# A gated delta-rule layer: eight rounds of a head written out, and another order of the round's steps

## The chip, the cores and the metric

The kernel runs on one core of one Trainium2 chip. The metric is device time of one execution in microseconds (us), smaller is better. TensorE is called PE below (its weight loads PEld), VectorE DVE, ScalarE ACT, GpSimd POOL and the sync engine SP.

## The reference, cut to what matters

The input x has 4 sequences of 1024 tokens with 256 features. It is layer-normalised; a recurrent attention layer and a feed-forward layer both read the result, and the output is x + s * silu(f). Nearly all the time goes to the recurrent layer, s:

```python
qkv = x @ W_qkv.T; z = x @ W_z.T
beta = sigmoid(x @ W_b.T); decay = exp(-softplus(x @ W_a.T + dt_bias) * exp(A_log))
qkv = causal_conv(qkv, conv_w)            # 4 taps, per channel
q, kk: 16 heads of 128; v: 32 heads of 128 (two for each q/k head); kk = kk / norm(kk)
def step(state, inp):                     # over the 1024 tokens of a sequence
    Sk = einsum('bhi,bhipj->bhpj', k_t, state)
    delta = (v_t - Sk) * b_t
    state = state * d_t + einsum('bhi,bhpj->bhipj', k_t, delta)
    return state, einsum('bhi,bhipj->bhpj', q_t, state)
y = (rmsnorm(out, norm_w) * silu(z)) @ W_out.T
```

## The kernel before, in words

The program has four stages: normalisation and rates, feed-forward, `attention`, and `combine`. The first two take the first 840 us or so and the last one the final 60; everything between is `attention`.

`attention` works head by head (16 heads, each with two value heads), and within a head span by span (8 spans of 512 tokens, two to a sequence). A span of one head is a stage, and there are 128. A span holds 4 chunks of 128 tokens. Inside a chunk the recurrence is solved as a triangular system: its inverse is built by doubling blocks, in 12 steps that the code calls levels, `("lv", 0)` to `("lv", 11)`. Levels 0 to 7 are 64 tiny 32x32 matmuls each on PE (lines 872 and 876, as the profile counts them), level 8 has 32 (line 880), level 9 has 48, levels 10 and 11 have 16 of 64x64 each. Between two levels stands a small piece of work on DVE or ACT: an even level's result is masked by DVE (line 1191), an odd level's is copied by ACT (line 1064) and transposed by DVE (line 1196).

Between chunks the state is handed on, in three steps a chunk, `b1`, `b2` and `b3`:
- `b1`: PE multiplies the state by keys and queries (line 952); DVE makes `rhs` (line 1227) and ACT makes `o_in` (line 1089).
- `b2`: PE applies the inverse to `rhs` (line 961); ACT copies the result to `delta` (line 1095).
- `b3`: PE makes the state's increment (line 970) and the output's inner part (line 973); DVE updates `state` (line 1242) and adds up `o` (line 1247), which the next chunk's `b1` waits for; ACT sums squares of `o`.

Around these stand: `proj` (projection of one of K, Q, V0, V1, six matmuls, evicted by ACT), `tap` (one convolution tap on DVE), `ktr`, `kback`, `vtr` (transposes on PE; ACT evicts `vtr` and `kback`, and DVE `ktr`), `kk` (PE makes key and query products; DVE multiplies by the decay), `qk` (DVE only), `compact` (DVE cuts out the blocks from which level 0 starts), `place` (POOL spreads the result of level 7), `on` (POOL and DVE normalise `o`), `oT` (PE transposes `o`, DVE gates it by `sz` into `og`, line 1258), `y` (PE output projection, DVE adds to `yacc`), `z` (PE gate projection, ACT tanh, DVE `sz`, line 1216), `load`, `stats`, `wo` (DMAs on SP), and `split`/`zsplit` (weights of the next head, once a head).

The order of all this is one hand-written list, `round_steps()`. Each entry is a step and the number of stages by which it runs ahead. A round walks the list once, so it mixes work of up to four stages, and every engine takes its own part of each step in the order of the list: there is no scheduler, and an engine whose next instruction waits holds up everything that stands behind it. Waits compare a semaphore with a count; in a loop the count is a register.

`run` (in `attention`) lays out the rounds: some incomplete ones ahead, then a loop over the 16 heads. In the kernel before, the first four rounds of a head are an inner loop of two passes with two rounds each (`LOOPED = 4`), and the other four are written out. At each end of a pass every engine branches back.

Of the kernel before, what the change touches and what calls it, by code (L numbers as in the profile page):

```python
# [25 lines left out]
BATCH, SEQ = 4, 1024  # L26
# [5 lines left out]
SPAN = 512  # L32
# [4 lines left out]
HEAD_STAGES = SPANS  # L37
# [14 lines left out]
NSTAT = 5  # L52
K_, Q_, V0_, V1_ = range(4)
BEFORE = 2
LOOPED = 4
ORDER = [K_, V0_, V1_, Q_]
NTH = [ORDER.index(x) for x in range(4)]

# [1 line left out]
def round_steps():  # L60


    return [
        (("z",), 0), (("qk", 1), 1), (("zsplit",), 1), (("lv", 11), 0), (("split", 0), 3), (("b1", 0), 0),
        (("lv", 0), 1), (("split", 2), 3), (("tap", V1_, 2), 1), (("load",), 2), (("b2", 0), 0), (("tap", K_, 1), 2),
        (("lv", 1), 1), (("b3", 0), 0), (("lv", 2), 1), (("b1", 1), 0), (("lv", 3), 1), (("tap", V0_, 2), 2),
        (("b2", 1), 0), (("exp", 1), 2), (("lv", 4), 1), (("b3", 1), 0), (("tap", K_, 0), 2), (("tap", V1_, 1), 1),
        (("lv", 5), 1), (("b1", 2), 0), (("decay",), 2), (("place",), 1), (("lv", 6), 1), (("tap", V1_, 0), 1),
        (("split", 1), 2), (("stats",), 2), (("split", 3), 2), (("b2", 2), 0), (("tap", V0_, 1), 2), (("lv", 7), 1),
        (("b3", 2), 0), (("lv", 8), 1), (("b1", 3), 0), (("tap", V0_, 0), 2), (("ktr",), 2), (("b2", 3), 0),  # L70
        (("vtr", 1), 1), (("proj", V1_), 2), (("kdec",), 1), (("b3", 3), 0), (("proj", Q_), 2), (("lv", 9), 1),
        (("tap", Q_, 2), 2), (("on",), 0), (("proj", K_), 3), (("kback",), 2), (("tap", Q_, 1), 2),
        (("tap", Q_, 0), 2), (("exp", 0), 2), (("proj", V0_), 3), (("lv", 10), 1), (("oT",), 0), (("kk", 0), 2),
        (("qk", 0), 2), (("kk", 1), 2), (("tap", K_, 2), 3), (("y",), 0), (("wo",), 1), (("vtr", 0), 2),
        (("compact",), 2),
    ]


# [461 lines left out]
def attention(nc, w_kqv, w_z, conv_w, norm_w, w_out, masks, ident_c, xhi, xlo, yacc, g_dram, st_dram):  # L540
# [5 lines left out]
    with ExitStack() as ctx:  # L546
# [15 lines left out]
        wo = sb("wo", [P, VPH, PAR, P])  # L562
# [12 lines left out]
        decay = sb("decay", [P, UNITS, P + 4])  # L575
        off = sb("off", [P, UNITS, P])
        qk = [sb(f"qk{f}", [P, UNITS, P]) for f in range(2)]
# [101 lines left out]
        def run(eng, do, head_start):  # L679

            reach = max(ahead for _, ahead in STEPS)

            def go(base, made, i, tok, r, head):
                for s, ahead in STEPS:
                    at = Index(eng, base, i + ahead, made)
                    t = tok(i + ahead)
                    first = r is not None and r + ahead == HEAD_STAGES
                    if s[0] in ("split", "zsplit", "wo"):
                        if first:
                            do(s, at, 0, t, head, first)  # L690
                        continue
                    do(s, at, (i + ahead) % 2, t, head, first)

            def fixed(b):
                for s, ahead in STEPS:
                    if b + ahead >= 0:
                        at = Index(eng, b + ahead, 0, {})
                        first = b + ahead == 0
                        if s[0] in ("split", "zsplit", "wo") and not first:
                            continue  # L700
                        do(s, at, (b + ahead) % 2, (b + ahead) * SPAN, None, first)

            for b in range(-reach, 0):
                fixed(b)
            with eng.Fori(0, HEADS) as h:
                head_start(h)
                with eng.Fori(0, LOOPED // 2) as pair:
                    base = eng.snap(h * HEAD_STAGES + pair * 2)
                    tok = eng.snap(pair * SEQ)
                    made = {}  # L710
                    for i in range(2):
                        go(base, made, i, lambda n: tok + n * SPAN, None, h)
                base = eng.snap(h * HEAD_STAGES + LOOPED)
                made = {}
                for i in range(HEAD_STAGES - LOOPED):
                    go(base, made, i, lambda n: (LOOPED + n) % HEAD_STAGES * SPAN, LOOPED + i, h)

        with nc.Block() as block:
            @block.sync
# [116 lines left out]
            def _(pe):  # L836
# [59 lines left out]
                def do(s, at, f, tok, h, first):  # L896
# [36 lines left out]
                    elif s[0] == "lv":  # L933
                        level(s[1], f, at)
                    elif s[0] == "z":
                        if f == 0 and at.shift == 0:
                            wait(pe, zlo_done, pe.snap(h + 1))
                        for p in range(VPH):
                            wait(pe, y_done[p], at.done(1))
# [14 lines left out]
                    elif s[0] == "b2":  # L954
                        c = s[1]
                        if c == 0:
                            wait(pe, lv_free[U6], at.done())
                        wait(pe, rhs_done[c], at.done())
                        wait(pe, oin_done[c], at.done())
                        for p in range(VPH):  # L960
                            mm = pe.matmul(SC[1][:, (2 + p) * P:(3 + p) * P], inv[f][:, 2 * c + p, :], rhs[:, p, :],  # L961
                                           start=True, stop=True)
                        mm.then_inc(dl_full, 1)
                    elif s[0] == "b3":
                        c = s[1]
                        if c == 0:
                            wait(pe, kdec_done, at.done())
                        wait(pe, delta_done[c], at.done())
                        for p in range(VPH):
                            pe.matmul(SC[0][:, p * P:(p + 1) * P], kdec[:, c, p, :], delta[:, p, :],  # L970
                                      start=True, stop=True)
                        for p in range(VPH):
                            mm = pe.matmul(SC[0][:, (2 + p) * P:(3 + p) * P], qk[f][:, 2 * c + p, :], delta[:, p, :],  # L973
                                           start=True, stop=True)
                        mm.then_inc(so_full[c], 1)
                    elif s[0] == "oT":
                        wait(pe, on_done, at.done())
                        for p in range(VPH):
                            for c in range(CPS):
                                mm = pe.transpose(SC[p][:, c * P:(c + 1) * P], o[:, 2 * c + p, :], ident[:])  # L980
                        mm.then_inc(oT_full, 1)
                    elif s[0] == "y":
                        if f == 0 and at.shift == 0:
                            wait(pe, wo_in, pe.snap(h * 16 + 16))
                        wait(pe, og_done, at.done())
                        for par in range(PAR):
                            for p in range(VPH):
                                mm = pe.matmul(SC[par][:], wo[:, p, par, :], og[:, p, :], start=p == 0, stop=p == 1)  # L988
                            mm.then_inc(y_full[par], 1)
# [385 lines left out]
```

## Time and profile before

| | |
|---|---|
| median of 3 runs | 6553.19 us (6547.25 to 6564.54) |
| profiled execution | 6541.71 us |
| its span, first to last instruction | 6539.9 us |
| mean granted clock of PE | 0.946 |
| PE busy | 85% of the span |
| DVE busy | 66% |
| ACT busy | 46% |
| POOL busy | 20% |

The profile is of one execution. A row of the waits names an engine and the line at which it sat idle, who ended the wait, the total in us, how often, and the longest. "issue" stands for idle time in which the engine waited for nothing that the profile shows. A row of the timeline gives start, duration, engine, line, operation, output and inputs, the number of instructions merged, and the idle time ahead of it with what ended it. Matmuls overlap in the pipeline, so what a step costs PE is the distance from its start to the next step's start and not the duration in its row.

### The profile page before, as it was taken

The page shows a single profiled execution, that of the slowest core. Times are in us where ns is not written, and L with a number is a line of the kernel's source. Part 1 is how long each engine was busy: PE and PEld are TensorE (multiplying, and loading weights), DVE is VectorE, ACT ScalarE, POOL GpSimd, SP SyncE. Part 2 cuts the span into 40 slices and gives each one's busy share as a digit, 9 for nine tenths or more (in the row PEclk, how much of TensorE's full clock was granted, in tenths as well). Part 3 has the DMA queues.
Part 4 walks back from the last instruction along what each step waited for, and adds up shares of the span by engine and source line. Part 5 has one row for each costly group of instructions (what it writes and reads, how often), then busy time and mean ns, then how long its engine had stood idle before and what let it go on. Part 6 is the DMA issues. An engine that isn't in the chain of part 4 may idle for free. (4 is left out here: it accounts for less than half of the span.)

```text
span 6539.9 us, 238815 instructions
## 1 busy us (share of the span) xinstructions
PE 5586.1 (85%) x100940; PEld 4338.6 (66%) x100940; DVE 4336.8 (66%) x8496; ACT 3021.1 (46%) x9393; POOL 1277.7 (20%) x1047
## 2 busy tenths in 40 slices
PE   4399978889888888898989888888888898888885
PEld 1278756667666666676767666666666676666664
DVE  6633356766676767676767677666767676667675
ACT  2133345454544545454445544444445454545443
POOL 0000022222212222222222221222222222212221
PEclk7699989999999999999999999999999999999998
DMA  1100010000000000000000000000000000000002
GB/s 45 43 10 6 6 32 16 23 16 19 16 23 16 19 16 16 23 13 23 16 23 13 22 16 23 16 19 16 23 13 16 23 16 20 16 23 14 22 16 87
DMA packets 198556, 135.70 MB, mean 21 GB/s; under 512 B 46656, under 2 KB 180544, under 8 KB 197056
## 3 DMA queue, kind: packets, MB, share of 16 engines
q1 hardware_dynamic: 195328, 116.01, 6.8%
q8 instruction: 839, 13.75, 0.8%
q10 hardware_dynamic: 2176, 4.19, 0.2%
q14 instruction: 213, 1.74, 0.1%
HBM read 108.63 MB, written 11.53 MB: 18 GB/s over the span
## 5 line engine op out<-in xcount | busy, mean ns | idle before, releaser
L1143 DVE SCALAR_TENSOR_TENSOR conv<-raw,cw,conv 128x512 f32<-128x512 f32 x1168 | 886.0, 785 | 4.5 <-ACT conv L1033 4.2
L952 PE MATMUL SC<-state,kq 128*128 128x256 f32 x2048 | 636.8, 437 | 167.6 <-DVE sz L1216 91.2
L797 POOL TENSOR_SCALAR_AFFINE_SELECT decay<-decay 128x1024 f32<-128x1024 f32 x130 | 142.0, 1093 | 2757.4 <-DMA decay<-g_rows 2757.4
L1106 ACT ACTIVATE o_squares<-o 128x128 f32<-128x128 f32 x1024 | 308.3, 301 | 788.1 <-DVE o L1247 788.1
L872 PE MATMUL LV<-t_c,off_c 32*32 32x32 f32 x33024 | 453.4, 197 | 228.9 <-issue 221.5
L872 PEld LDWEIGHTS LV<-t_c,off_c 32*32 32x32 f32 x33024 | 368.2, 109 | 334.4 <-issue 297.5
L811 POOL TENSOR_TENSOR inv<-u_c,where 128x1024 f32<-128x1024 f32 x129 | 303.0, 2349 | 1318.8 <-DVE u_c L1196 1318.8
L1089 ACT ACTIVATE o_in<-SC,st 128x128 f32<-128x128 f32 x1024 | 319.7, 363 | 510.1 <-PE SC L952 510.1
L952 PEld LDWEIGHTS SC<-state,kq 128*128 128x128 f32 x2048 | 376.9, 205 | 254.9 <-DVE sz L1216 108.8
L876 PE MATMUL LV<-w_c,u_c 32*32 32x32 f32 x33024 | 424.2, 199 | 69.6 <-issue 67.0
L876 PEld LDWEIGHTS LV<-w_c,u_c 32*32 32x32 f32 x33024 | 359.2, 111 | 177.7 <-issue 132.4
L849 PE MATMUL PJ<-xhi,w_hi 128*128 128x512 f32 (+1 forms) x1044 | 459.6, 440 | 19.3 <-DVE w_lo L1128 19.3
L1143 DVE SCALAR_TENSOR_TENSOR kq<-raw,cw,kq 128x512 f32<-128x512 f32 x390 | 292.3, 750 | 276.0 <-ACT kq L1033 271.3
L988 PE MATMUL SC<-o,wo 128*128 128x512 f32 x1024 | 472.3, 604 | 0.0
L961 PE MATMUL SC<-rhs,inv 128*128 128x128 f32 x2048 | 379.0, 311 | 87.3 <-ACT o_in L1089 61.0
L1242 DVE SCALAR_TENSOR_TENSOR state<-state,st,SC 128x128 f32<-128x128 f32 x1024 | 309.8, 344 | 173.8 <-PE SC L973 168.3
L1191 DVE TENSOR_TENSOR w_c<-LV,mask 128x256 f32<-128x256 f32 x516 | 218.2, 423 | 310.7 <-PE LV L872 308.4
L849 PE MATMUL PJ<-xhi,w_lo 128*128 128x512 f32 (+1 forms) x1044 | 413.1, 396 | 0.0
L849 PE MATMUL PJ<-xlo,w_hi 128*128 128x512 f32 (+1 forms) x1044 | 411.3, 394 | 0.0
L1196 DVE STREAM_TRANSPOSE u_c<-t_c 128x256 f32<-128x256 f32 x516 | 228.5, 443 | 244.2 <-ACT t_c L1064 241.5
L961 PEld LDWEIGHTS SC<-rhs,inv 128*128 128x128 f32 x2048 | 288.1, 203 | 145.9 <-DVE rhs L1227 76.7
L1227 DVE SCALAR_TENSOR_TENSOR rhs<-SC,st,val 128x128 f32<-128x128 f32 x1024 | 306.1, 340 | 104.0 <-PE SC L952 100.4
(168 smaller groups left out, 12704.9 us busy)
## 6 DMA issues: line engine op xcount, KB each, us to landing
decay<-g_rows SPq DMA_DIRECT2D x260, 256.0 KB, 4.3
w_raw<-in_w_kqv SPq DMA_DIRECT2D x17, 512.0 KB, 4.4
z_raw<-in_w_z SPq DMA_DIRECT2D x17, 256.0 KB, 4.3
wo<-in_w_out SPq DMA_DIRECT2D x17, 256.0 KB, 2.6
ffn_gate<-fg SPq DMA_DIRECT2D x8, 512.0 KB, 3.1
xb<-in_xT SPq DMA_DIRECT2D x8, 512.0 KB, 4.4
gb<-ffn_gate SPq DMA_DIRECT2D x8, 512.0 KB, 5.9
out<-gb ACTq DMA_DIRECT2D x8, 512.0 KB, 6.2
```

Of the source, the lines that this page charges most:

```text
L811: pool.tensor_tensor(inv[f][:].rearrange("q u (k t) -> q u k t", k=BLKS), bc(u_c[:], 2, [P, UNITS, BLKS, BLK]), bc(where[:], 1, [P, UNITS, ...
L849: mm = pe.matmul(bank[:], w[:, par, x, :], src[:, par, at], start=n == 0, stop=n == 5)
L872: mm = pe.matmul(to[blk, u, :], off_c[blk, u, :], t_c[blk, u, :], start=True, stop=True)
L876: mm = pe.matmul(to[blk, u, :], u_c[blk, u, :], w_c[blk, u, :], start=True, stop=True)
L952: pe.matmul(SC[k][:, 0:2 * P], kq[f][:, c, k, :], state[:].rearrange("q p j -> q (p j)"), start=True, stop=True).then_inc(full, 1)
L961: mm = pe.matmul(SC[1][:, (2 + p) * P:(3 + p) * P], inv[f][:, 2 * c + p, :], rhs[:, p, :], start=True, stop=True)
L988: mm = pe.matmul(SC[par][:], wo[:, p, par, :], og[:, p, :], start=p == 0, stop=p == 1)
L1089: ins = act.activation(o_in[:, p, :], SC[1][:, p * P:(p + 1) * P], ACT.Identity, scale=st[f][:, EG, 2 * c + p:2 * c + p + 1])
L1106: ins = act.activation(o_squares[:, p, :], o[:, 2 * c + p, :], ACT.Square, accum_out=osq[:, 2 * c + p:2 * c + p + 1])
L1143: dve.scalar_tensor_tensor(out=conv_out(f, x), in0=frm, scalar=cw[:, x, tap:tap + 1], in1=conv_out(f, x), op0=ALU.mult, op1=ALU.add)\
L1227: ins = dve.scalar_tensor_tensor(out=rhs[:, p, :], in0=SC[0][:, p * P:(p + 1) * P], scalar=st[f][:, NEGEGP, 2 * c + p:2 * c + p + 1], in1= ...
L1242: ins = dve.scalar_tensor_tensor(out=state[:, p, :], in0=state[:, p, :], scalar=st[f][:, EGC, 2 * c + p:2 * c + p + 1], in1=SC[0][:, p * P ...
```

## The change

The constant `LOOPED` and the inner loop go: all eight rounds of a head are written out in pairs, and only the loop over the heads is left. `first`, which marks the round in which a step starts a new head, is worked out by `(r + ahead) % HEAD_STAGES == 0` for every step; so PE's waits for the next head's `z` weights and for `wo` are made once a head and not at every pair of the loop. Token offsets become constants.

The list of steps gets a new order. What each step does is unchanged, and so are the matmuls, their shapes and the buffers. Five steps change their distance ahead: `("split", 0)` 3 to 4, `("qk", 0)` 2 to 1, `("vtr", 0)` 2 to 1, `("proj", V0_)` 3 to 2, `("tap", K_, 2)` 3 to 2, and `("tap", V1_, 2)` goes from 1 to 2. PE's part of the list, in order:

```
before: z lv11 b1.0 lv0 b2.0 lv1 b3.0 lv2 b1.1 lv3 b2.1 lv4 b3.1 lv5 b1.2 lv6 b2.2 lv7 b3.2 lv8 b1.3
        ktr b2.3 vtr1 projV1 b3.3 projQ lv9 projK kback projV0 lv10 oT kk0 kk1 y vtr0
after:  z lv11 lv0 b1.0 lv1 b2.0 vtr0 b3.0 lv2 b1.1 lv3 b2.1 projV0 b3.1 lv4 b1.2 lv5 b2.2 vtr1 b3.2
        lv6 b1.3 lv7 b2.3 b3.3 projV1 lv8 ktr projQ lv9 projK oT lv10 kback y kk0 kk1
```

```diff
-LOOPED = 4
...
-        (("z",), 0), (("qk", 1), 1), (("zsplit",), 1), (("lv", 11), 0), (("split", 0), 3), (("b1", 0), 0),
-        (("lv", 0), 1), (("split", 2), 3), (("tap", V1_, 2), 1), (("load",), 2), (("b2", 0), 0), (("tap", K_, 1), 2),
-        (("lv", 1), 1), (("b3", 0), 0), (("lv", 2), 1), (("b1", 1), 0), (("lv", 3), 1), (("tap", V0_, 2), 2),
-        (("b2", 1), 0), (("exp", 1), 2), (("lv", 4), 1), (("b3", 1), 0), (("tap", K_, 0), 2), (("tap", V1_, 1), 1),
-        (("lv", 5), 1), (("b1", 2), 0), (("decay",), 2), (("place",), 1), (("lv", 6), 1), (("tap", V1_, 0), 1),
-        (("split", 1), 2), (("stats",), 2), (("split", 3), 2), (("b2", 2), 0), (("tap", V0_, 1), 2), (("lv", 7), 1),
-        (("b3", 2), 0), (("lv", 8), 1), (("b1", 3), 0), (("tap", V0_, 0), 2), (("ktr",), 2), (("b2", 3), 0),
-        (("vtr", 1), 1), (("proj", V1_), 2), (("kdec",), 1), (("b3", 3), 0), (("proj", Q_), 2), (("lv", 9), 1),
-        (("tap", Q_, 2), 2), (("on",), 0), (("proj", K_), 3), (("kback",), 2), (("tap", Q_, 1), 2),
-        (("tap", Q_, 0), 2), (("exp", 0), 2), (("proj", V0_), 3), (("lv", 10), 1), (("oT",), 0), (("kk", 0), 2),
-        (("qk", 0), 2), (("kk", 1), 2), (("tap", K_, 2), 3), (("y",), 0), (("wo",), 1), (("vtr", 0), 2),
-        (("compact",), 2),
+        (("z",), 0), (("split", 1), 2), (("lv", 11), 0), (("tap", V0_, 0), 1), (("lv", 0), 1), (("b1", 0), 0),
+        (("qk", 0), 1), (("lv", 1), 1), (("b2", 0), 0), (("vtr", 0), 1), (("b3", 0), 0), (("tap", V1_, 1), 1),
+        (("lv", 2), 1), (("b1", 1), 0), (("load",), 2), (("split", 3), 2), (("tap", K_, 2), 2), (("tap", K_, 1), 2),
+        (("lv", 3), 1), (("zsplit",), 1), (("qk", 1), 1), (("b2", 1), 0), (("proj", V0_), 2), (("b3", 1), 0),
+        (("decay",), 2), (("lv", 4), 1), (("tap", K_, 0), 2), (("b1", 2), 0), (("tap", V1_, 0), 1), (("lv", 5), 1),
+        (("b2", 2), 0), (("vtr", 1), 1), (("tap", V0_, 2), 2), (("b3", 2), 0), (("lv", 6), 1), (("tap", V0_, 1), 2),
+        (("b1", 3), 0), (("lv", 7), 1), (("place",), 1), (("b2", 3), 0), (("b3", 3), 0), (("proj", V1_), 2),
+        (("lv", 8), 1), (("stats",), 2), (("on",), 0), (("ktr",), 2), (("proj", Q_), 2), (("lv", 9), 1),
+        (("kdec",), 1), (("proj", K_), 3), (("oT",), 0), (("tap", Q_, 2), 2), (("tap", Q_, 1), 2), (("lv", 10), 1),
+        (("split", 2), 3), (("tap", Q_, 0), 2), (("kback",), 2), (("tap", V1_, 2), 2), (("y",), 0), (("wo",), 1),
+        (("split", 0), 4), (("exp", 0), 2), (("kk", 0), 2), (("exp", 1), 2), (("kk", 1), 2), (("compact",), 2),
...
-                    first = r is not None and r + ahead == HEAD_STAGES
+                    first = (r + ahead) % HEAD_STAGES == 0
...
-                with eng.Fori(0, LOOPED // 2) as pair:
-                    base = eng.snap(h * HEAD_STAGES + pair * 2)
-                    tok = eng.snap(pair * SEQ)
+                for r in range(0, HEAD_STAGES, 2):
+                    base = eng.snap(h * HEAD_STAGES + r)
                     made = {}
                     for i in range(2):
-                        go(base, made, i, lambda n: tok + n * SPAN, None, h)
-                base = eng.snap(h * HEAD_STAGES + LOOPED)
-                made = {}
-                for i in range(HEAD_STAGES - LOOPED):
-                    go(base, made, i, lambda n: (LOOPED + n) % HEAD_STAGES * SPAN, LOOPED + i, h)
+                        go(base, made, i, lambda n: (r + n) % HEAD_STAGES * SPAN, r + i, h)
...
-                        if f == 0 and at.shift == 0:
+                        if first:
                             wait(pe, zlo_done, pe.snap(h + 1))
...
-                        if f == 0 and at.shift == 0:
+                        if first:
                             wait(pe, wo_in, pe.snap(h * 16 + 16))
```

## Rows read from the trace of the kernel before

**Rows 1.** The page: its head, busy times, and the queue that brings instructions.

```profile
span 6539.9 us, 238815 instructions
...
PE 5586.1 (85%) x100940; PEld 4338.6 (66%) x100940; DVE 4336.8 (66%) x8496; ACT 3021.1 (46%) x9393; POOL 1277.7 (20%) x1047
...
q8 instruction: 839, 13.75, 0.8%
```

**Rows 2.** Windows: length; busy PE, PEld, DVE, ACT, POOL; PE's clock; DMA.

```profile
2985.08:3161.66 176.58, 156.02 (x3056) 121.67 (x3057) 118.32 (x243) 83.73 (x273) 39.76 (x32) 0.95 0.07 20
3161.66:3330.59 168.93, 153.02 (x3060) 118.82 (x3058) 125.30 (x255) 88.36 (x288) 38.76 (x32) 0.98 0.07 16
889.40:6476.20 5586.80, 4948.38 (x97792) 3849.92 (x97792) 3893.12 (x7953) 2762.64 (x8976) 1254.69 (x1024) 0.96 0.07 18
```

**Rows 3.** Waits of PE in attention (889.4 to 6476.2 us).

```profile
PE LV L872 <- issue: 218.6, 197, 4.0
PE SC L952 <- DVE sz L1216: 91.2, 128, 3.5
PE SC L952 <- DVE o L1247: 74.0, 212, 0.4
PE LV L876 <- issue: 67.0, 61, 1.6
PE SC L961 <- ACT o_in L1089: 61.0, 188, 0.4
PE LV L880 <- issue: 51.7, 59, 1.6
PE SC L849 <- issue: 43.0, 31, 1.7
```

**Rows 4.** Timeline of PE: b1 at a head's start; z at the inner loop's second pass.

```profile
2991.06 1.76 PE L952 MATMUL SC<-state,kq 128*128 128x256 f32 x4 [1.92 <-DVE sz L1216]
...
3075.04 0.49 PE L849 MATMUL SC<-xhi,z_hi 128*128 x1 [1.32 <-issue]
```

**Rows 5.** Timeline of PE: one chunk's steps from b1 to a level that halts midway.

```profile
3034.66 1.13 PE L952 MATMUL SC<-state,kq 128*128 128x256 f32 x4 [0.36 <-DVE sz L1216]
3035.72 0.75 PE L872 MATMUL LV<-t_c,off_c 32*32 32x32 f32 x64
3036.73 0.68 PE L961 MATMUL SC<-rhs,inv 128*128 128x128 f32 x4 [0.26 <-ACT o_in L1089]
3037.34 0.75 PE L876 MATMUL LV<-w_c,u_c 32*32 32x32 f32 x64
3038.02 0.71 PE L970 MATMUL SC<-delta,kdec 128*128 128x128 f32 x4
...
3041.72 0.26 PE L872 MATMUL LV<-t_c,off_c 32*32 32x32 f32 x6 [1.91 <-issue]
```

**Rows 6.** Timeline of ACT: o_in and delta of the same chunk.

```profile
3035.96 0.62 ACT L1089 ACTIVATE o_in<-SC,st 128x128 f32<-128x128 f32 x2 [1.04 <-PE SC L952]
3037.45 0.38 ACT L1095 ACTIVATE delta<-SC 128x256 f32<-128x256 f32 x1 [0.86 <-PE SC L961]
```

**Rows 7.** Timeline of PE at the round's end: vtr, lv10, oT, kk, y.

```profile
3057.59 0.60 PE L921 MATMUL TP<-ident,conv 128*128 128x128 f32 x4
3057.95 0.48 PE L849 MATMUL PJ<-xhi,w_hi 128*128 x1
...
3065.84 1.14 PE L889 MATMUL LV<-t_half,off 64*64 64x64 f32 x16
3066.92 1.09 PE L980 MATMUL SC<-ident,o 128*128 128x128 f32 x8
3067.84 1.89 PE L930 MATMUL TP<-kq 128*128 128x256 f32 x8
3069.58 3.70 PE L988 MATMUL SC<-o,wo 128*128 128x512 f32 x8
```

**Rows 8.** Timeline of DVE: the gating of o after oT.

```profile
3068.12 1.41 DVE L1258 SCALAR_TENSOR_TENSOR o<-SC,nw,sz 128x512 f32<-128x512 f32 x2
```

## The prediction

> **What bounds the kernel now.** I read the page first, then the windows, then PE's own waits, then the timeline of one round. The page gives 6539.9 us of span, with PE busy 85% and DVE 66% [rows 1]: PE is the engine to follow. The window over attention is 5586.80 us for 128 rounds, 43.65 us each; PE is busy 4948.38 us of it (38.66 a round), so it idles 638 us, 4.99 us a round [rows 2]. No engine's work is changed, so that idle time, and what the clock gives back, is all that the change can win. The granted clock there is 0.96, so PE spends about 8% of the time at its lower level (1.2 GHz) and the rest at 2.4.
>
> PE's waits split the idle time [rows 3]. Divided by 128:
> - inside levels, put down to "issue": 218.6 + 67.0 + 51.7 = 337.3 us, 2.64 a round. The timeline shows what it is: a level stops in the middle, after 58 of its 64 matmuls, for 1.91 us and resumes by itself [rows 5]. No semaphore stands inside a level, so PE lacks instructions. The queue that brings them carried 839 packets of 13.75 MB, 16.4 KB each [rows 1]; for PE's 201,880 matmuls and weight loads that is about one packet for 240 instructions, some 6.5 a round;
> - `b1` waits for `sz` of DVE: 91.2 us, 128 times;
> - `b1` waits for `o`: 74.0 us; `b2` waits for `o_in`: 61.0 us;
> - `z` by "issue", 31 times, 43.0 us: 1.39 each. It is the first work after a branch back, of the inner loop's second pass [rows 4] or of the head loop.
>
> **What the levels' distance is worth.** Not one wait of PE for DVE's masked or ACT's copied level shows among PE's waits [rows 3]; each level starts right behind the step before it [rows 5]. Moving the levels apart therefore takes away no wait of that kind: 0 us. It counts only in what it puts between other steps, and in how much work PE has queued when instructions run short.
>
> **The sum, part by part.** It is made against the profiled execution's 6541.7 us, which is 0.2% under the median of 6553.2.
>
> 1. The branch of the inner loop goes, once a head: 16 x 1.39 = -22 us. The head's own branch stays. The registers, the constant offsets and the two waits a head that go are left at nothing: PE issues them while it works off queued matmuls, and their price without that cover is inside term 5's range.
>
> 2. `sz`. `z`'s result goes to ACT, then DVE, then `b1`, with only `lv11` between on PE. An ordinary round waits 0.36 [rows 5], the first of a head more (1.92 in one) [rows 4]. If 112 rounds take 0.35, 39 us, the 16 first ones have the other 52 us. `lv0` now stands before `b1` as well and costs PE 0.68 (a level's distance from start to start: 3038.02 - 3037.34) [rows 5]. That covers 0.35 whole and 0.68 of the long ones: 39 + 11 = -50 us. DVE must have finished `compact` by then. The new list puts it behind `kk`, `kk` behind `y`; I count its end about 3 us into the next round, ahead of `lv0` at 4. Ends: -50 and 0.
>
> 3. `b2` to `b3`. `b3` needs `delta`. In the chunk shown `b2` starts at 3036.73, ACT starts `delta` at 3037.45 and takes 0.38, so 3037.83 [rows 5, 6]; the hand-over to PE I estimate at 0.12, that from `o_in`'s end (3036.58) to `b2`'s start (3036.70 to 3036.73). So `b3` can't start before 1.22 after `b2`. Before, a level or `vtr1` and a projection lay between in all four chunks: 0.61 + 0.68 = 1.29 or more, no wait. Now chunk 1 has `projV0` between, chunks 0 and 2 have only a `vtr` (0.36, from 3057.59 to 3057.95 [rows 7]), and chunk 3 has nothing. The waits are 1.22 - 0.61 - 0.36 = 0.25 twice and 0.61 once: 1.11 a round, +142 us. Fetch halts don't hide these, as no level lies in the gap. Some of it comes back, since PE's queue fills during such a wait; ends +142 and +90. I take +125.
>
> 4. `oT` to `y`. DVE starts gating at 3068.12, 1.20 after `oT` began (3066.92), and takes 1.41 [rows 7, 8]; `y` began at 3069.58, 2.66 after `oT`, with `kk` (1.74) between. Now `lv10` (1.08) and `kback` (four transposes like `vtr`, 0.36) are between: 0.92 + 1.08 + 0.36 = 2.36. Wait 0.30, +38 us. Ends: 0 (if DVE starts earlier) and +50.
>
> 5. Where the instruction packets end. In the head shown the looped half took 176.58 us and the written-out half 168.93 [rows 2], with the same steps. Taking off the `sz` wait (1.92) and the inner branch (1.32) [rows 4] from the first and a head branch (1.39) from the second leaves 173.3 against 167.5: 5.8 us a head that neither branch explains. A packet's end returns to the same step in both passes of the loop, and where that is a level PE halts twice. With eight different rounds the places are spread. 16 x 5.8 = 93 us is one end, 0 the other; the written-out half is one draw of four rounds, so I take half, -45.
>
> 6. Cover. A halt shows less when PE has long matmuls queued. `lv4` now follows a projection and a `b3`, `lv8` a projection, `lv2` and `lv6` have a `vtr` more in front. That reaches only halts in the first part of a level: the one shown, at matmul 58, keeps nearly all [rows 5]. I take a third to two fifths off the 337 us, -130. Half of that comes back, because a halt before `b1` or `b2` hides waits for `o` or `o_in`, and these reappear: +65. Net -65. Ends: -170 (all halts gone, half given back) and 0; a bad draw of places is +80, estimated from the 5.8 us a head of term 5.
>
> 7. Clock: busy time was 156.02 in the half at 0.95 and 153.02 in that at 0.98 [rows 2]. About a seventh fewer idle stretches give an estimated -15, ends -40 and +20.
>
> The levels' order on POOL, DVE and ACT: `place` now shares POOL with `on` ahead of `ktr` and `kdec`, in about 3 us less room before `oT`; by my count `on` still ends half a us before `oT` begins. `load` waits on SP for `qk1`, now about 14 us into a round; what is queued behind it on SP (`stats`, `wo`) is wanted a round later, and the decay rows are wanted 20 us later. `split` of K moves to another round but is once a head. Each is 0, at the price of its lateness if the cover is gone.
>
> Sum: -22 - 50 + 125 + 38 - 45 - 65 - 15 = -34 us. Against the median, 6553 - 34 = 6519 us. The fetch terms are the least sure and lean to the gain, the hand-over terms are the surest.
>
> **Where rule and trace part.** The levels halt in the middle for want of instructions [rows 5]. The Trainium skill's page "Runtime: NRT & Kernel Launch", section "Instruction fetch mechanics", says that crossing from one block of instructions to the next is mostly hidden since issue is slower than the refill; by it terms 5 and 6 would be 0. The trace disagrees: 337 us of such halts. The same section says that a taken branch outside the fetched window stalls and that full unrolling is to be preferred; the trace agrees, with 1.39 us for PE. If only that rule and the hand-over waits counted, the rival "slower" below is the outcome.
>
> **The rivals.**
> - *Forecast*: small gains in fetching outweigh the new waits by a little. -20 to -110 us. Chance 0.42.
> - *Fetching gains much more*: every round becomes like the written-out half and cover takes half the rest. -93 for term 5, -110 for term 6, clock -40, others as above (+91): about -150, 6400 us. For it: 337 us are there to win. Against: a halt near a level's end can't be covered. Chance 0.15.
> - *They cancel*, or the new order leaves PE the same idle time in other places: 6553 +- 20. Chance 0.18.
> - *Slower: the state's hand-over.* Terms 3 and 4 come in full at `b3` and `y` (142 + 38), less 72 for terms 1 and 2, and halts stay as they are: +108, 6661; with half of term 5 and a little cover, +60. It decides once the halts shrink by less than about a sixth. For it: the missing cover in chunks 0, 2 and 3 is plain in the list. Chance 0.25.
>
> The range reaches from 6400 to 6625, all but the outer parts of the second and fourth. About 20 us, 0.3%, is what a measurement tells from no change. Faster by more: 0.42 x 0.9 + 0.15 = 0.53; within: 0.04 + 0.18 = 0.22; slower: 0.25.
>
> **What would show it.** Term 1: `z` by "issue" only 15 or 16 times. Term 2: `b1` hardly waits for `sz` outside the heads' starts. Term 3: a new row, `b3` (L970) waiting for `delta`, three times a round and above 100 us. Term 4: `y` waiting for `o` of L1258, 0.3 each. Terms 5 and 6: the "issue" rows of the levels falling from 337 to about 180 to 220. Wrong would be: `lv0` late for `compact`, `oT` late for `on`, or instruction halts that grow.

## The result, and the profile after

The changed kernel takes 6172.83 us (median of 4 runs, 6163.25 to 6178.73), the kernel before 6557.68 us beside it: ratio 0.9413, 95% interval 0.9394 to 0.9432. That is 385 us less. The forecast was 6519 us with a range from 6400 to 6625: the sign was right, the size was missed by a factor of eleven and the range did not hold it.

The page of the changed kernel, its head and busy times, then the window over attention (length; busy PE, PEld, DVE, ACT, POOL; granted clock; DMA):

```profile
span 6173.0 us, 237122 instructions
...
PE 5457.5 (88%) x100930; PEld 4203.0 (68%) x100930; DVE 4261.5 (69%) x8494; ACT 3071.2 (50%) x9389; POOL 1339.6 (22%) x1047
```

```profile
887.83:6109.10 5221.27, 4818.50 (x97794) 3715.22 (x97792) 3817.90 (x7952) 2814.43 (x8976) 1317.47 (x1024) 1.00 0.08 19
```

Against [rows 2], attention shrank from 5586.8 to 5221.3 us, so nearly all of the span's 367 us lies there. PE's idle time fell from 638.4 to 402.8 us (-236), and its busy time from 4948.4 to 4818.5 us (-130) for the same matmuls: the granted clock rose from 0.96 to 1.00. By the trace's clock records attention spent 392 us at 1.2 GHz before and 46 us now. A round takes 40.8 us in place of 43.65.

PE's waits in attention, to be laid beside [rows 3] (all line numbers are 7 lower than before):

```profile
PE SC L945 <- DVE o L1240: 120.8, 355, 0.3
PE SC L963 <- ACT delta L1088: 60.6, 128, 0.5
PE SC L842 <- issue: 51.0, 30, 2.2
PE SC L945 <- DVE sz L1209: 26.9, 65, 0.6
PE SC L954 <- ACT o_in L1082: 25.0, 97, 0.3
PE LV L869 <- issue: 22.8, 53, 1.1
PE LV L865 <- issue: 16.0, 23, 1.9
PE SC L981 <- DVE o L1251: 5.4, 28, 0.5
```

The halts inside levels ("LV ... issue") are the largest difference: 337.3 us before, 22.8 + 16.0 = 38.8 us now. Everything else moves by tens: `sz` 91.2 to 26.9, `o` 74.0 to 120.8, `o_in` 61.0 to 25.0, `z` by issue 43.0 to 51.0, and the new wait of `b3` for `delta`, 60.6.

The timeline of PE in the first two chunks of a round:

```profile
2935.11 0.75 PE L869 MATMUL LV<-w_c,u_c 32*32 32x32 f32 x64
2936.12 0.68 PE L954 MATMUL SC<-rhs,inv 128*128 128x128 f32 x4 [0.26 <-ACT o_in L1082]
2936.64 0.60 PE L914 MATMUL TP<-ident,conv 128*128 128x128 f32 x4
2937.37 0.68 PE L963 MATMUL SC<-delta,kdec 128*128 128x128 f32 x4
2937.89 0.61 PE L966 MATMUL SC<-delta,qk 128*128 128x128 f32 x4
2938.43 0.75 PE L865 MATMUL LV<-t_c,off_c 32*32 32x32 f32 x64
2939.53 1.13 PE L945 MATMUL SC<-state,kq 128*128 128x256 f32 x4 [0.35 <-DVE o L1240]
```

Level 2 (2938.43) runs through; the level in [rows 5] stopped after 58 matmuls for 1.91 us. Ahead of it stand sixteen matmuls of `b2`, `vtr` and `b3` that take 2.3 us (2936.12 to 2938.43), where before there were 64 tiny ones, 0.7 us, and `b3`.

Three readings of the trace's records, of which the profile prints no row, say how such a halt comes about.

First, where. Counted in the order of issue from the start of a head, all 44 halts above 0.3 us in levels 0 to 8 of the changed kernel lie at the same place of a block of 256 instructions (remainder 244 or 245), and 256 instructions are one packet. So it is in the kernel before, with two such places, since the inner loop's second pass runs the same code again. In all twelve kernels below, too, there is one such place, or two with the inner loop. PE halts that long in these levels only where a packet ends.

Second, when. In the kernel before, these halts (270 in attention) ended 2.2 to 2.8 us (5th to 95th percentile, median 2.38) after a packet on the instruction queue had started; in the changed kernel the 44 and 15 more inside `z` have nearly the same median, 2.40. These 2.4 us are not the length of the stop: in 141 of the 270, PE's sequencer (the part that hands instructions to the array) still completed a record of its own more than 0.3 us after the packet's start. What decides when a packet starts stays open.

Third, the semaphore record that the sequencer leaves in front of each level shows how far it is ahead of the array. The lead is the time from that record's end to the level's first matmul. The array goes on until the work that the sequencer has handed over is used up, so a lead hides that much of a stop. Medians of the lead, in us:

| in front of level | 1 | 2 | 3 | 4 | 5 | 6 | 7 | 8 |
|---|---|---|---|---|---|---|---|---|
| before | 0.36 | 0.50 | 0.69 | 0.22 | 0.46 | 0.06 | 0.15 | 0.50 |
| changed | 0.08 | 0.98 | 0.06 | 1.66 | 0.69 | 1.02 | 0.69 | 2.30 |

So the theory to be tested, A: the new order hides the packets' ends, because fewer and longer instructions stand in front of levels 2, 4, 6 and 8, and the sequencer gets ahead there. The first rival, B: the eight written-out rounds put the packets' ends in harmless places.

### The profile page after: what moved, and what is told of

It is laid out like the page before. It is cut to its first block and busy times, and to the rows that moved or that the text cites. A ratio compares the mean times of both kernels' runs of the same rounds, so it can differ in the third digit from the quotient of the medians.

```text
span 6173.0 us, 237122 instructions
## 1 busy us (share of the span) xinstructions
PE 5457.5 (88%) x100930; PEld 4203.0 (68%) x100930; DVE 4261.5 (69%) x8494; ACT 3071.2 (50%) x9389; POOL 1339.6 (22%) x1047
## 5 line engine op out<-in xcount | busy, mean ns | idle before, releaser
L945 PE MATMUL SC<-state,kq 128*128 128x256 f32 x2048 | 581.9, 407 | 154.4 <-DVE o L1240 120.8
L945 PEld LDWEIGHTS SC<-state,kq 128*128 128x128 f32 x2048 | 348.3, 190 | 235.8 <-DVE o L1240 161.4
L1074 ACT ACTIVATE sz<-SC 128x512 f32<-128x512 f32 x256 | 152.9, 597 | 657.3 <-PE SC L842 657.3
L842 PE MATMUL PJ<-xhi,w_hi 128*128 128x512 f32 x1042 | 460.5, 442 | 20.9 <-DVE w_lo L1121 20.9
L869 PE MATMUL LV<-w_c,u_c 32*32 32x32 f32 x33024 | 400.2, 194 | 25.3 <-issue 22.8
L963 PE MATMUL SC<-delta,kdec 128*128 128x128 f32 x2048 | 348.3, 293 | 81.6 <-ACT delta L1088 60.6
L865 PE MATMUL LV<-t_c,off_c 32*32 32x32 f32 x33024 | 398.0, 194 | 19.9 <-issue 16.0
L842 PE MATMUL PJ<-xlo,w_hi 128*128 128x512 f32 x1042 | 413.0, 396 | 0.0
L842 PE MATMUL PJ<-xhi,w_lo 128*128 128x512 f32 x1042 | 412.9, 396 | 0.0
L963 PEld LDWEIGHTS SC<-delta,kdec 128*128 128x128 f32 x2048 | 277.7, 190 | 173.5 <-ACT delta L1088 120.2
L865 PEld LDWEIGHTS LV<-t_c,off_c 32*32 32x32 f32 x33024 | 337.5, 105 | 81.9 <-issue 20.9
L804 POOL TENSOR_TENSOR inv<-u_c,where 128x1024 f32<-128x1024 f32 x129 | 307.0, 2380 | 358.8 <-DVE u_c L1189 332.2
```

The costliest lines, as they stand in the source:

```text
L804: pool.tensor_tensor(inv[f][:].rearrange("q u (k t) -> q u k t", k=BLKS), bc(u_c[:], 2, [P, UNITS, BLKS, BLK]), bc(where[:], 1, [P, UNITS, ...
L842: mm = pe.matmul(bank[:], w[:, par, x, :], src[:, par, at], start=n == 0, stop=n == 5)
L865: mm = pe.matmul(to[blk, u, :], off_c[blk, u, :], t_c[blk, u, :], start=True, stop=True)
L869: mm = pe.matmul(to[blk, u, :], u_c[blk, u, :], w_c[blk, u, :], start=True, stop=True)
L945: pe.matmul(SC[k][:, 0:2 * P], kq[f][:, c, k, :], state[:].rearrange("q p j -> q (p j)"), start=True, stop=True).then_inc(full, 1)
```

## The experiments

All fourteen kernels, with the ratio to the kernel before on the same chip, the idle time inside levels over all of attention, and the mean granted clock of the whole execution:

| kernel | ratio | 95% interval | halts in levels, us | clock |
|---|---|---|---|---|
| before | 1 | | 337 | 0.946 |
| changed | 0.9413 | 0.9394 to 0.9432 | 39 | 0.971 |
| 1 old order, written out | 1.0048 | 1.0028 to 1.0069 | 309 | 0.939 |
| 2 new order, looped | 0.9588 | 0.9568 to 0.9608 | 28 | 0.962 |
| 3 changed, padded by 128 | 0.9492 | 0.9472 to 0.9511 | 64 | 0.970 |
| 4 before, padded by 128 | 1.0047 | 1.0031 to 1.0062 | 318 | 0.943 |
| 5 levels 2, 4, 6 back | 1.0016 | 1.0000 to 1.0032 | 229 | 0.951 |
| 6 no lead at 2, 4, 6 | 0.9675 | 0.9655 to 0.9695 | 126 | 0.959 |
| 7 changed, padded by 32 | 0.9362 | 0.9342 to 0.9382 | 17 | 0.973 |
| 8 ktr between b2 and b3 | 0.9387 | 0.9362 to 0.9413 | 39 | 0.971 |
| 9 levels 2, 6 back | 0.9831 | 0.9810 to 0.9851 | 174 | 0.961 |
| 10 level 4 back | 0.9629 | 0.9607 to 0.9650 | 105 | 0.967 |
| 11 idle work at level 4 | 0.9677 | 0.9657 to 0.9698 | 141 | 0.957 |
| 12 idle work at level 3 | 0.9908 | 0.9887 to 0.9928 | 250 | 0.951 |

The halts are the rows "PE LV ... issue" of the waits. Of the 250 us of kernel 12, 234 are at the start of level 3, where its idle instructions stand, and not inside a level. A hundredth of the ratio is 66 us. The kernel before took 6543, 6584 and 6567 us on the chips of the three groups (1 to 4, 5 to 8, 9 to 12), so kernels of different groups are compared by ratios, and not finer than half a hundredth.

### 1 and 2: the two halves of the change

Kernel 1 keeps the old list and writes all rounds out:

```diff
-        (("z",), 0), (("split", 1), 2), (("lv", 11), 0), (("tap", V0_, 0), 1), (("lv", 0), 1), (("b1", 0), 0),
...
+        (("z",), 0), (("qk", 1), 1), (("zsplit",), 1), (("lv", 11), 0), (("split", 0), 3), (("b1", 0), 0),
...
```

> The old order of steps with all eight rounds of a head written out: the first half of the change alone. Theory A (order: PE has more time-consuming work queued when its instructions run out, because a level no longer stands between b2 and b3): the levels go on halting, about 280 to 340 us of issue idle in levels, granted clock in attention near 0.96, time 6553 less about 22 for the inner branch and 0 to 90 for where the packets end, so 6440 to 6530 us. Theory B (placement: eight different rounds put the packets' ends in harmless places): most of the 385 us, 6150 to 6300 us, issue idle in levels under 120 us.

Kernel 2 is the kernel before, loop and all, with the new list.

> The new order of steps in the old loop (two passes of two rounds, then four written out): the second half of the change alone. Theory A: nearly the whole gain, 6173 plus about 22 to 60 for the inner branch and what follows it, so 6190 to 6240 us, issue idle in levels under 80 us. Theory B: 6350 to 6550 us, with halts in the looped rounds twice at the same level.

Kernel 1 is slower than the kernel before by 0.5%, kernel 2 faster by 4.1%. PE's waits in attention, of kernel 1:

```profile
PE LV L866 <- issue: 212.5, 164, 3.5
...
PE LV L870 <- issue: 63.8, 52, 1.9
PE LV L874 <- issue: 32.6, 41, 1.7
...
PE SC L843 <- issue: 15.5, 15, 1.5
```

and of kernel 2:

```profile
PE SC L848 <- issue: 115.1, 62, 2.8
...
PE LV L875 <- issue: 17.5, 48, 1.0
PE LV L871 <- issue: 10.7, 11, 1.4
```

Writing out alone leaves 309 us of halts; B falls. The places settle it too: kernel 1 and the changed kernel differ in the order alone and have about as many packet ends inside levels 0 to 8, 560 and 528, but 233 of them halt PE for more than 0.3 us in kernel 1 and 44 in the changed kernel. In kernel 1 the inner branch is gone, as `z` waits by issue 15 times and not 31, and it is worth nothing in the end: in rounds 2 and 3 of a head level 2 now halts 2.8 us. The order alone takes the halts to 28 us. With the new order, writing out is worth another 1.75% (0.9588 to 0.9413): `z` by issue falls from 115.1 us, 62 times, to 51.0, 30 times. Behind each branch back `z` halts twice, at its first matmul and at a place further on. So a branch back leaves PE's sequencer with no lead, and a packet's end in the `z` behind it then shows; for the changed kernel, kernel 7 below shows that the second place is one. The rest of the 1.75% is not laid to a wait; the clock rose from 0.962 to 0.971. So the halves don't add: -4.1% and +0.5% give -5.9% together. Theory A's own ranges were missed in both, though: 6573 us for 6440 to 6530, and 6276 us for 6190 to 6240. Kernel 2's excess is mostly in its `z` halts.

### 3, 4 and 7: moving the packets' ends

Kernels 3 and 7 are the changed kernel, kernel 4 the kernel before; 7 has 32 in place of 128.

```diff
+            if eng is nc.tensor:
+                for _ in range(128):
+                    eng.sem_inc(passed[2], 1)
             with eng.Fori(0, HEADS) as h:
```

> The changed kernel with 128 idle semaphore instructions on PE, once, ahead of the loop over heads (about 7 us once): half a packet, so every packet of the loop ends at another step. Theory A (cover by the order, wherever the packets end): within 1% of 6173, 6160 to 6230. Theory B (placement): the halts come back, 6250 to 6450 us, and issue idle in levels rises from 39 us to 150 or more.

> The kernel before with the same 128 idle instructions ahead of its loop over heads. Theory A: the halts move to other levels but their sum stays between 250 and 400 us, time 6480 to 6620. Theory B: the sum depends on the place, so it can fall well below 200 us and the time below 6400.

> The changed kernel with 32 idle semaphore instructions on PE, once, ahead of the loop over heads. In the changed kernel each head's first z halts 1.89 us after 7 matmuls, a packet's end. 32 instructions earlier that end falls ahead of the head. If the place of packets' ends is worth what the trace shows: 15 to 45 us less, 6130 to 6160 us. If it only moves the halt elsewhere: 6165 to 6190.

The padding is dearer than I expected: it shows as the longest wait of `z`, 18.2 us for 128 instructions in kernel 3 and 3.4 us for 32 in kernel 7. The records of these instructions stand 0.15 us apart.

```profile
PE SC L845 <- issue: 41.2, 16, 18.2
```

A packet starts in the middle of kernel 3's padding (at 889.26 us), and the records go on, from 883.5 to 903.1 us, with no gap above 0.31. So a packet's start by itself stops nothing. The halts fit a sequencer that stops only where the instructions it holds run out before the packet is in.

That halts sit where packets end is plain in kernel 4, too. The kernel before halts in round 1 of a head at matmul 58 of level 2 ([rows 5]); kernel 4, in the same round, at 53 of level 3:

```profile
3052.69 0.31 PE L879 MATMUL LV<-w_c,u_c 32*32 32x32 f32 x11 [1.54 <-issue]
```

Padding by 128 instructions, 64 matmuls with their loads, shifts a packet's end back by 64, and the next end comes 128 matmuls later: 58 - 64 + 128 = 122, less 64 of level 2 and 4 of `b1`, is 54. The sum of the halts stayed: 318 us for 337, and of its 0.5% (31 us) more than half is the padding itself. The place in the block of 256 moves as it must: from 244 or 245 in the changed kernel to 116 or 117 in kernel 3 and to 212 or 213 in kernel 7. With the new order the place matters little: kernel 3 is 0.8% above the changed kernel, 18 us of which are padding, and halts are 64 us. Kernel 7 moves the end that fell 7 matmuls into each head's `z` (2.00 us in the round shown here, at a branch without lead) out of the way:

```profile
2844.86 0.49 PE L842 MATMUL SC<-xhi,z_hi 128*128 128x512 f32 x1 [1.71 <-issue]
...
2848.73 0.73 PE L842 MATMUL SC<-xlo,z_hi 128*128 128x512 f32 x1 [2.00 <-issue]
```

Halts fell to 17 us, `z` by issue to 28.2. Its ratio, 0.9362, is the best of all; the two intervals (up to 0.9382, from 0.9394) don't meet, but they are from different chips, so a gain of 0.5% over the changed kernel is likely and not proved.

### 5, 9 and 10: levels put back between b2 and b3

```diff
-(("b2", 0), 0), (("vtr", 0), 1), (("b3", 0), 0), (("tap", V1_, 1), 1), (("lv", 2), 1),
+(("b2", 0), 0), (("lv", 2), 1), (("b3", 0), 0), (("tap", V1_, 1), 1), (("vtr", 0), 1),
...
-(("b2", 1), 0), (("proj", V0_), 2), (("b3", 1), 0), (("decay",), 2), (("lv", 4), 1),
+(("b2", 1), 0), (("lv", 4), 1), (("b3", 1), 0), (("decay",), 2), (("proj", V0_), 2),
...
-(("b2", 2), 0), (("vtr", 1), 1), (("tap", V0_, 2), 2), (("b3", 2), 0), (("lv", 6), 1),
+(("b2", 2), 0), (("lv", 6), 1), (("tap", V0_, 2), 2), (("b3", 2), 0), (("vtr", 1), 1),
```

Kernel 5 makes all three swaps, kernel 9 the first and the last, kernel 10 the middle one.

> The changed kernel with levels 2, 4 and 6 put back between b2 and b3 of chunks 0 to 2, each swapped with the transpose or projection that stood there (which now stands between b3 and the next b1). Theory A1 (what counts is what stands behind a level: long work between b2 and b3 lets PE's queue fill ahead of the next level): halts in levels come back, issue idle in levels 39 to over 150 us, granted clock in attention under 0.98, time 6300 to 6450. Theory A2 (what counts is how many levels stand in the chain of the four chunks, 8 now against 9, with a projection among them): within 1% of 6173 us, 6150 to 6240, and the wait of b3 for delta does not change much, as chunk 3's is the larger part of it.

> The changed kernel with only levels 2 and 6 back between b2 and b3, each swapped with a transpose; the V0 projection stays between b2 and b3 of chunk 1. In the run with all three back, 215 us of halts in levels returned, and o_in was late by 0.6 us a round because ACT evicts the projection just ahead of it. Theory A1 (each level counts by what stands in front of it): halts at levels 2 and 6 come back and no others, about 1.2 us a round, 150 us, clock in attention 0.97 to 0.98, o_in's wait stays near 25 us; 6350 to 6450 us. Rival (it was the moved projection that cost the gain): 6170 to 6240 us.

> The changed kernel with only level 4 back between b2 and b3 of chunk 1, swapped with the V0 projection. Theory A1: halts of level 4 (0.4 to 0.6 us a round, 50 to 80 us) and the late o_in ahead of chunk 2's b2 (about 0.65 us a round, 80 us), with the clock's share 6300 to 6400 us. Rival: all of the 410 us, over 6500 us.

Three swaps in a list of 66 steps take back the whole gain (1.0016). Of the rest of the new order, and of the writing out, nothing is left over in the time. PE's waits of kernel 5:

```profile
PE LV L865 <- issue: 221.2, 199, 3.2
PE SC L945 <- DVE o L1240: 135.1, 266, 1.4
PE SC L954 <- ACT o_in L1082: 122.1, 228, 0.9
```

The leads in front of levels 2, 4 and 6 fell from 0.98, 1.66 and 1.02 us to 0.35, 0.22 and 0.40, and the halts rose from 39 to 229 us. (The order has more changes than these: seven steps in all run another distance ahead, `tap` of V0 among them with 2 to 1. Kernel 5 keeps them.) By its ratio the time is 6568 us, some 120 above the range that I gave A1, because the swaps cost in two other ways as well, and the single ones show which. Kernel 9 (+4.2 hundredths, 275 us) has 174 us of halts, and `b1` waits 213 us for `o` in place of 121, as only a `vtr` stands between `b3` and `b1` now:

```profile
PE SC L945 <- DVE o L1240: 213.4, 384, 1.5
PE LV L865 <- issue: 163.8, 125, 3.4
```

Kernel 10 (+2.2 hundredths, 142 us) has 105 us of halts, and `b2` waits 113 us for `o_in` in place of 25, since ACT evicts the moved projection just ahead of it:

```profile
PE SC L954 <- ACT o_in L1082: 112.9, 222, 0.9
PE LV L865 <- issue: 93.6, 68, 1.9
```

The halts came back where theory A1 puts them, by the trace's records: 164 of the 170 us inside levels at levels 2 and 6 in kernel 9, 90 of 101 us at level 4 in kernel 10. Level 4 shows the lead alone, as 112 packets end inside it in all of these kernels: with a lead of 1.66 us none halts PE for more than 0.3 us, with 0.22 (kernel 5) 91 do. The lead is not all, though: level 3 of the changed kernel has 0.06 us, and none of the 32 packet ends inside it halts. Its packets must have started earlier against the need, and why is open. The two add up to kernel 5: 4.2 + 2.2 = 6.4 against 6.0 hundredths. What is not in these waits goes with the clock, 0.971 down to 0.961, 0.967 and 0.951.

### 6: the same order, but no lead

A level back in its old place changes more than the lead. Kernel 6 leaves all work where it is and only makes PE's sequencer wait, ahead of levels 2, 4 and 6, for the `b3` in front to end. Nothing needs this wait.

```diff
                         wait(pe, lv_free[n - 1], at.done())
+                        if n in (2, 4, 6):
+                            wait(pe, so_full[n // 2 - 1], at.done(1))
```

> The changed kernel with one more wait on PE ahead of levels 2, 4 and 6, for the end of the b3 just before: PE's sequencer can't run ahead of its array there, while the order of all work stays. Theory A (halts are hidden by work that the sequencer has already queued): issue idle rises at and in levels 2, 4, 6 and where packets end behind them, 0.2 to 0.4 us at each such level's start (75 to 150 us) and 50 to 150 us of halts within levels on top; 6300 to 6480 us. Rival (halts went for another reason, for instance that fetches don't fall together with the decay rows' DMA any more): only the level starts' 75 to 150 us, halts inside levels stay near 39 us; 6250 to 6320 us.

It took 0.9675, 172 us more than the changed kernel:

```profile
PE LV L871 <- issue: 94.0, 100, 1.6
...
PE SC L947 <- DVE o L1242: 45.1, 248, 0.2
...
PE LV L867 <- issue: 32.4, 34, 1.9
```

The halts came back inside levels and not only at the three starts, and behind the waits, not at them: level 7 halts 0.9 to 1.3 us in four rounds of eight, level 6 0.8 to 1.2 where it halts in four others, level 5 1.0 in one (medians by round), levels 2 and 4 nowhere. By the medians levels 2, 4 and 6 start only 0.17 us later behind `b3` than in the changed kernel, which is some 65 of the 172 us; halts in levels are 88 us more. The packets' ends lie within three instructions of where they were in a head. The rival (halts went because fetches no longer meet the decay rows' DMA) falls, since the DMA issues are where they were.

### 11 and 12: spending the lead

Kernel 11 is this; kernel 12 has `n == 3`.

```diff
+                    if n == 4:
+                        for _ in range(12):
+                            pe.sem_inc(passed[2], 1)
                     to = compact(n)
```

> The changed kernel with 12 idle semaphore instructions on PE in front of level 4 in every round. They take PE's sequencer about 0.6 us and the array nothing. In the changed kernel the sequencer passes the wait of level 4 1.66 us ahead of the array. Theory A (that lead can be spent): the time stays within 40 us of 6173, 6165 to 6215. Rival (the sequencer itself is the bound): 0.6 us in every round, 77 us, and more: 6250 or above.

> The same 12 idle instructions in front of level 3, which the sequencer reaches with a lead of 0.06 us. Theory A: they come out in full, 0.6 us a round less what the later wait for o_in absorbs (0.1), so 60 to 100 us: 6230 to 6290 us. Rival (such instructions are free wherever they stand): 6165 to 6215 us.

Both missed my numbers, because I took 0.05 us for such an instruction, the length of its record, where the records stand 0.15 apart. Twelve are 1.8 us of sequencer time a round, 232 us in all. In front of level 3, reached with 0.06 us of lead, they cost 4.95 hundredths, 325 us; in front of level 4, with 1.66 us, 2.64 hundredths, 173 us. By its number alone kernel 11 came out as its rival said (6250 us or above). PE's waits in levels, of kernel 11 and of kernel 12:

```profile
PE LV L872 <- issue: 98.0, 80, 3.3
...
PE LV L868 <- issue: 42.6, 88, 2.0
```

```profile
PE LV L872 <- issue: 238.0, 146, 2.0
...
PE LV L868 <- issue: 12.2, 10, 2.1
```

The same instructions differ by 152 us by their place alone, and the waits show what the lead did. In kernel 12 the array stands still at level 3's start in every round, 234 us in all: the twelve come out in full, and inside the levels halts even fell (13 us, from 35). In kernel 11 only 17 us show at level 4's start. But it was not nearly free either: inside levels 5 to 7 it halts 119 us, levels 6 and 7 27 us before and level 5 never. The lead that it spends is missing at the packet's end behind it. A lead is a store with one content, and not slack at each place. Both kernels also move the packets' ends, by twelve instructions a round; kernels 3 and 7 show what that is worth with this order, under one hundredth.

### 8: the next candidate

```diff
-(("b2", 3), 0), (("b3", 3), 0),
+(("b2", 3), 0), (("kturn",), 2), (("b3", 3), 0),
```

`kturn` is what `ktr` does on PE and ACT; DVE and POOL do theirs at the old place.

> The changed kernel with the four transposes of ktr on PE (and ACT's squares of them) moved between b2 and b3 of chunk 3, where PE waits 0.47 us for delta with nothing to do. If that wait is PE's alone: 60.6 us of it fall to under 15 us and the time to 6115 to 6150 us. If something behind it is late next (the normalisation of o, which starts with b3 of chunk 3, or the gating ahead of y): 6160 to 6200 us and idle before oT or y instead.

```profile
PE SC L981 <- DVE o L1251: 23.0, 118, 0.3
```

The wait for `delta` (60.6 us) is gone, `y` waits 23.0 us for the gated `o` in place of 5.4, and the ratio, 0.9387, can't be told from 0.9413. By the trace's medians over the rounds `y` starts 34.97 us into a round, as before (34.96), though `oT` starts 0.19 earlier. So something behind the wait binds, as the second outcome said, but it is not the hand-over from the last `b3` that it named. POOL and DVE in one round of kernel 8:

```profile
2956.87 2.39 POOL L804 TENSOR_TENSOR inv<-u_c,where 128x1024 f32<-128x1024 f32 x1 [2.78 <-DVE u_c L1189]
2963.07 1.68 POOL L798 TENSOR_TENSOR krn<-ksq,minus_half 128x4 f32<-128x4 f32 x1 [0.28 <-POOL ksq L795]
2964.78 0.69 DVE L1142 TENSOR_TENSOR key<-TP,krn 128x512 f32<-128x512 f32 x1 [0.93 <-POOL krn L798]
2965.39 1.40 DVE L1251 SCALAR_TENSOR_TENSOR o<-SC,nw,sz 128x512 f32<-128x512 f32 x2
```

The gating (L1251) stands behind `key` on DVE, `key` waits for POOL's `krn` in 127 rounds, and POOL works almost without a gap from `place` (L804), which waits for level 7's result (`u_c`), to `krn`. It does not wait for the squares of `o` even once. From `place` to `y` it is 9.96 us by the medians in the changed kernel and 9.97 in kernel 8. So `y` is set by POOL's chain of `place`, `on` and `ktr`. The next candidate is there; no run tries it.

## Why the prediction was wrong, point by point

**What bounds the kernel** was read rightly: PE, its halts for instructions at packets' ends (the padding shows their place), and the clock as part of what can be won.

**The levels' distance** was taken to be worth nothing as a dependency. That is right: no wait of PE for a level's DVE or ACT part shows in any run. That it counts "in how much work PE has queued" stood there too, and that decides the gain: kernel 5 loses all of it.

**Term 1**, the inner branch, -22: the branch's wait went (15 waits in kernel 1), but `z` by issue rose to 51.0 us: 15 waits behind the head's branch and 15 at the packet's end in the same `z`. Net +8.

**Term 2**, `sz`, -50: -64.

**Term 3**, `b2` to `b3`, +125: starts of `b2` and `b3` are 1.25 us apart in the timeline above (2936.12 to 2937.37), where I had 1.22, and 1.15 and 1.16 in chunks 2 and 3 by the medians. Less the work between (0.97, 0.97 and 0.61), that is 0.28 + 0.18 + 0.55, about 1.0 us a round, 129 us. Right, though the waits show only 60.6: the end of the `vtr` fills most of the short ones.

**Term 4**, `y` behind the gating, +38: `oT` to `y` is 2.73 us by the medians against 2.36 of work, 0.37 a round, 47 us. Right in size, by some luck: I had the gating start 1.20 us after `oT`, as in the kernel before. It starts 1.27 after it, because it stands behind `key`, which waits for POOL; kernel 8 shows that this bound holds when `oT` is earlier. The prediction saw less room for POOL there and put it at 0. The waits show 5.4 us, since `kback`'s end fills the rest.

**Term 5**, where the packets end, -45: wrong. The difference between the looped and the written-out half does not carry over to eight written-out rounds: with the old order halts were 309 for 337 us and the time rose by 0.5%.

**Term 6**, cover, -65: this is the step that failed. I let cover count only in the first part of a level and took a third to two fifths off 337 us; 298 of 337 went. The argument that a halt at matmul 58 can't be covered took it that a lead is used up early in a level. The runs show that it is not: in the changed kernel 89 of the 96 packet ends behind matmul 50 of a level pass without a halt above 0.3 us, and in kernel 5, with the lead at levels 2, 4 and 6 taken away, 60 of 128 halt. Kernels 6 and 11 took lead away at some levels, and the halts showed in levels behind these. I also gave back half of it to `o` and `o_in`; together these waits rose by 11 us (74.0 + 61.0 to 120.8 + 25.0), not 65.

**Term 7**, the clock, -15: -130, the second size that was missed. I took a seventh fewer idle stretches; with nine tenths of the halts gone, the clock is at its upper level nearly throughout (all but 46 us of attention). Over the runs clock and halts go together (0.939 to 0.951 at 229 to 337 us, 0.957 to 0.967 at 105 to 174, 0.970 to 0.973 at 17 to 64), with kernel 2, at 0.962 and 28 us, as an exception: it has 115 us of `z` waits instead. That the absent idle time is what raised the clock was not tested by itself. The terms' other misses are small: PE's idle gaps too short for the waits' rows grew by about 40 us.

**The skill's rule.** By the Trainium skill's page "Runtime: NRT & Kernel Launch", section "Instruction fetch mechanics", a block's crossing is mostly hidden. With the new order the trace agrees: 44 of 528 crossings in levels 0 to 8 halt PE for more than 0.3 us. With the old order, written out, 233 of 560 do, so it does not hold there. The same section prefers full unrolling; here it cost 0.5% with the old order and gained 1.75% with the new one.

**The rivals.** "Fetching gains much more" (chance 0.15) named cover and was still 230 us short (6400); its other half, every round like the written-out ones, is what kernel 1 refutes. The slower one had its hand-over waits right, and they were paid.

## What to carry to other kernels

Where PE's waits by "issue" lie inside a run of tiny matmuls, look at what the sequencer has handed over there: put steps with few, long instructions (projections, transposes, waits that must be waited anyway) in front of those with many short ones. Take no superfluous wait and no superfluous semaphore instruction in such a stretch. Without a lead it costs its own length, and with one it costs the packet's end behind it, which it lays bare. And try order and unrolling separately and together: unrolling alone looked worthless here and was worth 1.75% behind the new order.

Before filling a wait on the busiest engine, follow what stands behind it over all engines. In kernel 8 a wait of 60.6 us was filled and nothing was won, because POOL's chain set the next step.

## What was not expected of the hardware

- PE's instructions come in packets of 16.4 KB, 256 instructions. Halts above 0.3 us in levels 0 to 8 lie only where one ends, and they are over about 2.4 us after a packet's start (median 2.38 over 270 halts before, 2.40 over 59 after). Many packet ends show no halt: 484 of 528 in the changed kernel.
- A semaphore instruction takes PE's sequencer 0.15 us (128 of them 19.6 us), while its record is 0.05 long.
- PE at 1.00 of its clock did the same 97,790 matmuls of attention in 130 us less busy time than at 0.96.
